# Preparing three of four batches inside the attention loop, with row maxima over pairs of PSUM banks and causal masks added on TensorE

### Which function is being tuned?

```python
x = x + attn(layernorm(x))                   # attn normalises once more, with ln_w and ln_b
q, k, v = (einsum('bsd,hde->bhse', y, w) for w in (wq, wk, wv))
scores = einsum('bhse,bhte->bhst', q, k) / sqrt(8)
weights = softmax(scores + causal)           # causal: -inf above the diagonal
attn = einsum('bhst,bhte->bshe', weights, v) # heads joined, then @ wo, + x
```

### Which lines change?

- `prepare` handles batch 0 alone (and the statistics of the others), stores it, and loads groups 0 and 1.
- Batches 1 to 3 are prepared in six halves of 512 tokens during attention. Each half is four pieces (`yt`, `q`, `k`, `v`: transposes and products on TensorE, copies on ScalarE) in the same ring as the row pieces; GpSimd normalises and splits.
- The ring has two buffers of two banks. A row piece covers the same query tile for two heads, one bank each, and VectorE takes both maxima in one instruction. Where it holds the diagonal, TensorE first adds a triangle (identity times a bfloat16 mask tile) into the bank.
- Transposed outputs and maxima go through the ring too. One bank collects outputs, copied out by ScalarE after each half of a group. The maxima of a group are turned by one transpose instead of eight.
- All 16 groups are written out; before, `Fori` loops ran over three batches of four groups. The fill before the first round is 39 pairs and one turn.

```diff
+def row_units(tiles):
+    wide = [(qt, False, hs) for qt in range(tiles // 2, tiles) for hs in range(2)]
+    last = [(qt, True, hs) for hs in range(2) for qt in sorted(range(tiles), key=lambda t: -(t % 4))]
+    out = []
+    while wide or last:
+        out += last[:1] + wide[:1] + last[1:2]
+        wide, last = wide[1:], last[2:]
     return out
+def unit_width(unit):
+    return (unit[0] % 4 + 1) * P if unit[1] else 512
...
+def prepared_in(i, G):
+    return 2 * (i // G) + i % G if i % G < 2 else None
...
+def attention_plan(rounds, units, groups, HG, G):
...
+    ring = rows(0, 0, NU) + rows(1, 0, FIRST_TURN) + [("turn", 0)] + rows(1, FIRST_TURN, LEAD)
+    slots = {None: range(len(ring))}
+    ends = [max(k for k, r in enumerate(rounds) if r[0] == qh) for qh in range(2)]
+    sizes = {"yt": 500, "q": 700, "k": 700, "v": 400, "out": 1000, "turn": 0}
+    def cost_of(x):
+        return 2 * unit_width(units[x[2]]) + 150 if x[0] == "row" else sizes[x[0]]
+    for i in range(groups):
+        work = rows(i + 1, LEAD, NU) + rows(i + 2, 0, BEFORE_TURN)
+        work += [("turn", i + 1)] * (i + 1 < groups) + rows(i + 2, BEFORE_TURN, LEAD)
+        e = prepared_in(i, G)
+        if e is not None and e < 2 * (groups // G - 1):
+            for at, kind in ((4, "yt"), (7, "q"), (9, "k"), (11, "v")):
+                work.insert(at, (kind, e))
+        full = sum(cost_of(("row", 0, u)) for u in range(NU)) + sum(cost_of(x) for x in work if x[0] != "row") + 2 * sizes["out"]
+        cost = []
+        for k in range(NR):
+            for h in range(HG):
+                cost.append(rounds[(k + AHEAD) % NR][3] + 150 + (2 * rounds[k][3] if h == 0 else 0))
+        whole, spent, done, at = sum(cost), 0, 0, 0
...
+                while at < len(work) and (done + cost_of(work[at]) / 2) * whole <= spent * full:
+                    ring.append(work[at])
+                    done += cost_of(work[at])
+                    at += 1
+                if (k, h) == (NR - 1, HG - 1):
...
-                for b in range(B):
-                    store(b)
...
+                sp.wait_ge(s_st, 16 * 6)
+                for j in range(2):
+                    load_group(sp, 0, j)
...
+                statistics(1, slice(1, B))
                 for u in range(2):
-                    split_q(B - 1, u)
+                    split_q(u)
...
+                def split(e, a):
+                    c = 2 * e + a
+                    f, r, p = full[:, a], rest[:, a], parts[:, a]
+                    wait_apart(pool, s_part1, c + 1, s_passed_pool)
+                    pool.tensor_tensor(p[:, 1], f, p[:, 0], ALU.subtract)
+                    pool.tensor_tensor(r, f, p[:, 0], ALU.subtract).then_inc(s_rest, 1)
+                    wait_apart(pool, s_rest, c + 1, s_passed_pool)
+                    pool.tensor_tensor(p[:, 2], r, p[:, 1], ALU.subtract).then_inc(s_parts, 1)
...
+                for i in range(GROUPS):
+                    for k in range(NR):
+                        for h in range(HG):
+                            if turned.get(("turn", i + 1)) == (i, k, h):
+                                split_maxima(i + 1)
+                            for e in range(LATER):
+                                if turned["k", e] == (i, k, h):
+                                    split(e, 0)
+                                if turned["v", e] == (i, k, h):
+                                    split(e, 1)
+                                    if e + 1 < LATER:
+                                        normalise(e + 1)
+                        j, r = divmod(i * NR + k + AHEAD, NR)
+                        if r in diag and j < GROUPS:
+                            mask(j, r)
...
-                def lead(buf, b, g, h, qt, c, first, free):
...
-                    pe.matmul(rows[buf][:, 0:w], QS[0:STACK, g, h, qt * P:(qt + 1) * P],
-                              KS[0:STACK, g, h, c * 512:c * 512 + w], start=True, stop=True).then_inc(s_rows, 1)
...
+                def row_piece(buf, j, u):
+                    g = j % G
+                    qt, last, hs = units[u]
+                    n = unit_width(units[u])
+                    k0 = (qt + 1) * P - n if last else 0
+                    for x in range(2):
+                        h, bank = 2 * hs + x, psum[:, 2 * buf + x]
+                        if last:
+                            pe.matmul(bank[:, n - P:n], identb[:], triangle[:], start=True, stop=False, skip_group_check=True)
+                        piece = pe.matmul(bank[:, 0:n], QS[0:STACK, g, h, qt * P:(qt + 1) * P],
+                                          KS[0:STACK, g, h, k0:k0 + n], start=not last, stop=True, skip_group_check=True)
+                    piece.then_inc(s_rows, 1)
+                def turn_maxima(buf, j):
+                    pe.wait_ge(s_negm, j + 1)
+                    pe.transpose(psum[0:MROWS, 2 * buf].bitcast(BF16)[:, 0:P], negm[:, j % 2].rearrange("p c h t -> p (c h t)"),
+                                 identb[:]).then_inc(s_mturn, 1)
...
+                def fill(n):
+                    x = ring[n]
+                    if n >= 2:
+                        before = ring[n - 2]
+                        if before[0] == "row":
+                            pe.wait_ge(s_max, before[1] * NU + before[2] + 1)
...
+                def col(i, r, h):
...
+                    pe.matmul(cols[c % COLS][:, 0:n], KS[0:REACH, g, h, kt * P:(kt + 1) * P], QS[0:REACH, g, h, q0:q0 + n],
...
+                def values(i, k):
+                    g, R = i % G, i * NR + k
+                    qh, kt, q0, n = rounds[k]
+                    if kt == 0 and 2 * i + qh > 0:
+                        pe.wait_ge(s_oevac, 2 * i + qh)
...
+                        last = pe.matmul(outs[32 * h:32 * h + 32, q0 - qh * HQ:HQ],
+                                         VS[:, g, kt, h * VW:h * VW + 32], probs[:, R % 4, h, 0:n],
...
+                def evac(i, qh):
+                    act.wait_ge(s_pv, i * NR + ends[qh] + 1)
+                    act.activation(osum[:, qh], outs, ACT.Copy).then_inc(s_oevac, 1)
...
-                        dve.tensor_tensor_reduce(tile, tile, causal[:, 512 - n:], 1.0, MASKED, ALU.add, ALU.max,
-                                                 rowmax[:, w, qt, h:h + 1]).then_inc(s_max, 1)
...
-                        dve.reduce_max(firstmax[:, w, qt - whole, h:h + 1], tile, AX.X).then_inc(s_max, 1)
...
+                def maxima(buf, j, u):
+                    qt, last, hs = units[u]
+                    n = unit_width(units[u])
+                    c = cand[:, j % 2, qt, 2 * hs:2 * hs + 2, 0 if last else 1]
+                    pair = psum[:, 2 * buf:2 * buf + 2, 0:n]
+                    dve.wait_ge(s_rows, j * NU + u + 1)
+                    dve.reduce_max(c, pair, AX.X).then_inc(s_max, 1)
+                def join(j):
+                    dve.wait_ge(s_max, (j + 1) * NU)
+                    dve.tensor_reduce(negmax[:, j % 2].rearrange("p h t -> p t h"), cand[:, j % 2], AX.X, ALU.max,
+                                      negate=True).then_inc(s_whole, 1)
```

More of the change, by code:

```diff
@@ L42, in attention_plan @@
             rounds.append((qh, kt, q0, (qh + 1) * half - q0))
[L44 to L85, removed]
-    return out
+    return rounds
@@ new lines, in attention_plan, with rows @@
+def attention_plan(rounds, units, groups, HG, G):
+    NR, NU = len(rounds), len(units)
+    def rows(j, u0, u1):
+        return [("row", j, u) for u in range(u0, u1)] if j < groups else []
+    ring = rows(0, 0, NU) + rows(1, 0, FIRST_TURN) + [("turn", 0)] + rows(1, FIRST_TURN, LEAD)
[19 more added lines that the diff above has]
+            for h in range(HG):
+                begin = len(ring)
+                if i > 0 and (k, h) == (1, 2):
+                    ring.append(("out", i - 1, 1))
+                    done += sizes["out"]
+                if (k, h) == (ends[0] + 2, 0):
+                    ring.append(("out", i, 0))
+                    done += sizes["out"]
+                spent += cost[HG * k + h]
+                while at < len(work) and (done + cost_of(work[at]) / 2) * whole <= spent * full:
[3 more added lines that the diff above has]
+                if (k, h) == (NR - 1, HG - 1):
+                    ring += work[at:]
+                slots[i, k, h] = range(begin, len(ring))
+    slots["end"] = range(len(ring), len(ring) + 1)
+    ring.append(("out", groups - 1, 1))
+    return ring, slots
@@ L110, in build @@
     assert D == P and H * HD == P and S % 512 == 0
[L112 to L120, removed]
+    rounds = attention_rounds(S)
+    units = row_units(T)
+    ring, slots = attention_plan(rounds, units, B * G, HG, G)
+    NR, NU = len(rounds), len(units)
     diag = [r for r, (qh, kt, q0, n) in enumerate(rounds) if kt * P == q0]
@@ L270, in prepare @@
         rest = sb("rest", [P, 2, 2, W])
+        mask = sb("mask", [P, P])
         s_x = [sem(f"s_x{b}") for b in range(B)]
@@ L319, in _ @@
```

(274 more changed lines are left out.)

553 lines of the change are left out of this document (164 added, 389 removed).

### What does the profiler show before the change?

One profiled execution on the slowest core, in us unless ns is written; L12 is line 12 of the kernel. 1 busy time (PEld: TensorE's weight loads), 2 busy tenths in 40 slices (PEclk: granted clock), 3 DMA queues, 4 the chain that ended last, 5 costly groups with the idle time before them and its releaser, 6 DMA issues. The chain is left out here.

```text
span 822.5 us, 16398 instructions
## 1 busy us (share of the span) xinstructions
PE 690.5 (84%) x4324; PEld 317.9 (39%) x4324; DVE 549.6 (67%) x1766; ACT 460.6 (56%) x1002; POOL 223.7 (27%) x329
## 2 busy tenths in 40 slices
PE   0744397999999989999979999999987879968984
PEld 0522022333333333333323333333323856845763
DVE  3998397888888868888868888888600758211222
ACT  1454003777777747767757777767875545334430
POOL 8557000122121121121121221221222001761454
PEclk9966555999999989999999999999998859997997
DMA  6233522010210110211210101100081500433530
GB/s 112 78 142 132 177 85 85 24 52 26 68 52 27 67 59 18 72 36 38 72 41 36 61 23 61 63 11 2 2 210 35 124 1 19 155 134 123 148 105 22
DMA packets 65323, 57.50 MB, mean 70 GB/s; under 512 B 31569, under 2 KB 58962, under 8 KB 62928
## 3 DMA queue, kind: packets, MB, share of 16 engines
q1 hardware_dynamic: 54080, 48.08, 19.1%
q0 software_dynamic: 2560, 6.03, 2.0%
q10 hardware_dynamic: 8592, 2.30, 1.3%
HBM read 34.65 MB, written 21.64 MB: 68 GB/s over the span
## 5 line engine op out<-in xcount | busy, mean ns | idle before, releaser
L818 ACT ACTIVATE probs<-psum 128x512 f32<-128x512 f32 (+3 forms) x768 | 323.5, 499 | 148.1 <-PE psum L728 144.8
L707 PE MATMUL psum<-KS,QS 72*128 72x512 bf16 (+3 forms) x768 | 245.6, 350 | 36.2 <-PEq L293 22.2
L872 DVE CUSTOM_DVE_ANT_0 psum<-psum,causal 128x128 f32<-128x128 f32 (+3 forms) x512 | 246.2, 504 | 39.5 <-PE psum L707 38.3
L728 PE MATMUL psum<-QS,KS 128*128 128x512 bf16 (+3 forms) x768 | 235.3, 334 | 9.4 <-ACT probs L818 5.2
L876 DVE TENSOR_REDUCE firstmax<-psum 128x1 f32<-128x512 f32 x256 | 176.0, 687 | 52.6 <-PE psum L707 52.1
L743 PE MATMUL psum<-probs,VS 128*32 128x512 f32 (+3 forms) x1536 | 166.8, 506 | 8.1 <-issue 7.4
L685 POOL TENSOR_SCALAR_AFFINE_SELECT probs<-probs 128x512 f32<-128x512 f32 x128 | 81.2, 634 | 320.5 <-ACT probs L818 320.5
L728 PEld LDWEIGHTS psum<-QS,KS 128*128 128x128 bf16 x768 | 73.1, 98 | 190.6 <-ACT probs L818 135.9
L707 PEld LDWEIGHTS psum<-KS,QS 72*128 72x128 bf16 x768 | 74.7, 99 | 132.4 <-DVE rowmax L872 43.2
L872 DVE DVE_READ_ACCUMULATOR2_ANT rowmax<- 128x1 f32 x512 | 72.1, 141 | 0.6
L1237 POOL DMA_INDIRECT sorted_rows<-rowbuf,slot x32 | 31.5, 985 | 69.3 <-DVE slot L1460 59.9
(11 more groups left out here) (160 smaller groups left out, 612.2 us busy)
## 6 DMA issues: line engine op xcount, KB each, us to landing
QS<-q_parts SPq DMA_DIRECT2D x48, 192.0 KB
KS<-k_parts SPq DMA_DIRECT2D x48, 192.0 KB
sorted_rows<-empty SPq DMA_DIRECT2D x1, 4112.0 KB, 17.9
w_s<-in_L_ffn_w_dram SPq DMA_DIRECT2D x16, 256.0 KB, 4.4
VS<-v_columns SPq DMA_DIRECT2D x16, 236.0 KB
q_parts<-parts SPq DMA_DIRECT2D x8, 384.0 KB, 2.6
k_parts<-parts SPq DMA_DIRECT2D x8, 384.0 KB, 3.3
v_columns<-vwin SPq DMA_DIRECT2D x8, 334.0 KB, 3.7
```

The lines of the kernel that those rows point to most:

```text
L707: pe.matmul(rows[buf][:, 0:w], QS[0:STACK, g, h, qt * P:(qt + 1) * P], KS[0:STACK, g, h, c * 512:c * 512 + w], start=True, stop=True).then ...
L728: pe.matmul(cols[c % COLS][:, 0:n], KS[:, g, h, kt * P:(kt + 1) * P], QS[:, g, h, q0:q0 + n], start=True, stop=True).then_inc(s_cols, 1)
L818: act.activation(probs[:, r % 4, h, 0:n], cols[(r * HG + h) % COLS][:, 0:n], ACT.Exp).then_inc(s_exp, 1)
L872: dve.tensor_tensor_reduce(tile, tile, causal[:, 512 - n:], 1.0, MASKED, ALU.add, ALU.max, rowmax[:, w, qt, h:h + 1]).then_inc(s_max, 1)
```

### How fast was the old version?

| | |
|---|---|
| measured, median of 3 | 824.02 us (823.21 to 824.88) |
| profiled execution, own time | 824.7 us |
| its span | 822.5 us |
| TensorE busy in the span | 690.5 us (84%) |
| VectorE busy | 549.6 us (67%) |
| ScalarE busy | 460.6 us (56%) |
| GpSimd busy | 223.7 us (27%) |
| granted TensorE clock, mean | 0.91 |

### Did it help?

The changed kernel takes 981.83 us (974.94 to 985.89, 4 runs) against 824.45 us: 1.19 times as long (95% interval 1.183 to 1.197). It is slower by 157 us where a time of 793 us was forecast. A run more than 1.5% above the fastest of its kernel counts as slow, and the ratios are of the other runs alone.

What follows compares the result with a forecast made beforehand. The prediction took TensorE as the loop's limit. From 824 us it subtracted 51 (45 ahead of the first row, 6 in the fill) and added 20 for the loop, giving 793 us, range 766 to 818.

Steps and rivals of the forecast that it cites:

- added engine work to the loop (+10 to +30 us): Attention loop: triangles and pieces add TensorE work, fewer waits for row buffers offset part; net +10 to +30 us.
- VectorE's relief returns about 30 us of TensorE's waits: Attention loop: VectorE's share of a group falls some 4 us; about half returns in waits for row buffers, some 30 us.
- 45 us gone ahead of the first row: Preparation: with one batch instead of four, the first row product comes at 50 us instead of 95.86, 45 us gone.
- 6 us gone in the fill: Fill before the first round: 39 pairs at some 0.9 us take 35 us instead of 41, 6 us gone.
- triangles cost 21 to 35 us: Loop: 32 triangles a group at 60 to 90 ns, less maxima transposes saved, add 21 to 35 us over 14 groups.
- pieces cost 19 to 25 us: Loop: preparing three batches there brings TensorE 8.44 us each at a clock of 0.73, 19 to 25 us.
- The strongest way to lose: Loop: two row buffers, one output bank and queued pieces make each of 16 groups wait 4 us more, 837 us; slower: 0.13.

### Why was the prediction wrong?

The changed kernel took 982 us instead of 824; 793 were forecast.

**Main cause, missed altogether: each group's loads are issued two groups ahead instead of three.** The forecast added engine work to the loop (+10 to +30 us) and had no term for these loads, which it so put at nothing without a reason. The printed diff does not show their loop either. A load of seven transfers takes 19.6 us from first issue to use, and the loop asks for it some 11 us after the issue, as it begins the rows of a group two groups ahead; TensorE then stands waiting in nearly every group (13 recorded waits, 5.9 us on average, 8.8 at most), and after the wait of 8.8 us it came back at the 1.2 GHz clock. Issuing the loads one group earlier brought 982 us down to 901, and removing every wait for them 872 (857 in the shortest run): 110 to 125 of the 157 us. The kernel before, with only its loads moved from three ahead to two, went from 824 to 969 us. The trace before could have told how long such a load takes: one first issued at 172.16 us keeps the core's transfers at 74 GB/s from 185 to 190 us, and at 2 GB/s from 195 to 200 us (the last number of each line), so it lands some 20 us after its issue (an estimate).

```profile
172.16 0.80 SPq L134 DMA_DIRECT2D QS<-q_parts  x1
```

```profile
185.00:190.00 5.00, 5.00 (x37) 2.00 (x39) 4.22 (x13) 4.21 (x8) 0.54 (x2) 1.00 0.19 74
190.00:195.00 5.00, 4.89 (x33) 1.61 (x32) 4.07 (x15) 3.08 (x7) 0.63 (x1) 1.00 0.05 12
195.00:200.00 5.00, 4.74 (x39) 1.71 (x40) 4.51 (x17) 3.08 (x11) 1.27 (x2) 1.00 0.01 2
```

Of this clock the Trainium skill says, in TensorE: Matmul & The Clock Gate, "HAM oscillation — how this bites in real kernels", that a kernel whose TensorE waits for a transfer in each turn of its loop begins each turn at the slow clock. The trace agrees for a wait of 8.8 us: granted clock 1.00 before the wait, 0.50 in the 5 us window after it, 0.94 in the next.

How the loss splits is read from the changed kernel and the 872 us run without load waits, from the first to the last product of exponentials and values: TensorE's same 3682 products take 552.5 and 515.1 us of busy time at a granted clock of 0.87 and 0.95, and it is idle for 130.7 and 60.4 us. So 70 us are idle time and 37 us the lower clock.

**Step: VectorE's relief returns about 30 us of TensorE's waits. Wrong.** The forecast took VectorE's share of a group to fall by 4 us and half of that to come back. VectorE did get relief, 2.5 us: 23.4 us busy a group where no load waits, against 25.9 in one of before. But TensorE's recorded waits for VectorE in the loop before were only 9.9 us (6.3 and 3.6 us for the two kinds of maxima), so at most a third of the 30 us was there to return. In their place stand new waits, 3.6 us a group: for the one output bank (0.9), for a ring of two coarse buffers (1.5), for the maxima turn (1.2). Without load waits and without pieces a group still took 34.05 us, against 31.5 us before, and the kernel 844 us. What each of these three designs costs was read from waits alone; no run changed one by itself.

**Step: 45 us gone ahead of the first row. Nearly.** It was 36.6 us (95.86 to 59.29). The attention's first product came once the load queue had issued group 1 too, and one issue there lasted 10.1 us.

**Step: 6 us gone in the fill. Did not come.** From the first row product to the load of group 0's maxima it was 30.1 us before and 32.9 after, and to the first product with values 46.6 and 46.3. VectorE's work in the latter stretch did fall as forecast, from 41.2 to 35.9 us, but after the change it waited 9.9 us there for TensorE's row products, at a granted clock of 0.50.

**Step: triangles cost 21 to 35 us, from an estimate of 60 to 90 ns each. Somewhat dear:** taking them out was worth nothing as changed (985 us). With early loads 21 us went by the medians, but waits for loads that were 19 us shorter are in that. An undisturbed group took 34.0 us with triangles and 33.1 without, some 13 us over 14 groups. In dense stretches the starts of triangle and row product lie 60 ns apart, though the record gives each 220 ns. The Trainium skill gives 55.6 ns between starts of 128-column products at the higher clock (same page, "Wait — 56ns, not 53.3ns?"), close to the trace.

**Step: pieces cost 19 to 25 us. Right,** as far as shown: some 21 us by the groups of one batch at full clock (143.1 us with them, 136.2 without), 16 to 28 us by whole runs.

**The strongest way to lose, priced at 837 us,** named the ring, the output bank and queued pieces. Without load waits these and the triangles did give 857 to 872 us. The cause that carried the result was not in it.

Open: why the clock also fell, with no wait for a load, in two groups of the 872 us run (50.7 and 44.8 us, where the third of their kind took 37.5), and how much each of the new waits is worth by itself.

### What carries over to other kernels?

A change that shortens how far ahead data is loaded needs its own line in the sum: when the issue can happen, how long until landing, when the first user comes. A wait in every turn costs more than itself where the clock falls behind it (here 70 us idle and 37 us of slower work). And a relieved engine returns only what the trace shows others waiting for it, however busy it was.

### What did the runs show of the hardware?

The load queue can stall on an issue. Behind seven transfers in flight the eighth took 10.10 us to issue, where its neighbours took 0.6 and 0.7, and that held the start of the attention:

```profile
43.44 0.62 SPq L155 DMA_DIRECT2D VS<-v_columns  x1
44.10 10.10 SPq L151 DMA_DIRECT2D QS<-q_parts  x1
54.24 0.68 SPq L153 DMA_DIRECT2D KS<-k_parts  x1
```

A VectorE maximum over two banks costs 1222 ns for 2 x 512 columns, 1.78 times the 687 ns of one.
